# Second attention of a two-layer tower: two buffers for the loaded rows, loops of two steps, GpSimd's roots ahead of its bias addition

## The edit

`x` gets a second buffer, with a semaphore of its own for each, and a load now waits for the normalization of one step earlier. For this SyncE, ScalarE and VectorE run loops whose body holds two steps, so that the buffer is a constant in each; the number of turns is even, and one step more is written out behind the loop. TensorE and GpSimd keep loops of one step. In GpSimd's turn both roots now stand ahead of the bias addition. As the load no longer waits for the latest normalization, VectorE waits for `rstd1` before it overwrites `mv1`, and GpSimd waits for `normed` before it overwrites `rstd1` and `shift1`.

```diff
--- before.py
+++ after.py
@@ -63,6 +63,19 @@
         body(i)
     for i in range(count - ahead, count + behind):
         body(i)
+
+
+def pipelined_pairs(eng, body, count, ahead, behind):
+
+    first, last = behind + 1, count - ahead - (count - ahead - behind - 1) % 2
+    assert first % 2 == 0
+    for i in range(-ahead, first):
+        body(i, i % 2)
+    with eng.Fori(first // 2, last // 2) as g:
+        for k in range(2):
+            body(2 * g + k, k)
+    for i in range(last, count + behind):
+        body(i, i % 2)
 
 
 def paired(eng, body, count):
@@ -485,7 +498,7 @@
         def sb(name, shape, dt=F32):
             return ctx.enter_context(nc.sbuf_tensor("a1_" + name, shape, dt))
         wq, wk, wo, bqk, rows1, bound, thirds, ident = (held[n] for n in ("wq1", "wk1", "wo1", "b_qk1", "rows1", "bound", "thirds", "ident"))
-        x = sb("x", [T, GB, D]); xr = sb("xr", [T, GB, D]); xn = sb("xn", [T, GB, D]); xb = sb("xb", [T, GB, D]); xb2 = sb("xb2", [T, GB, D])
+        x = sb("x", [T, 2, GB, D]); xr = sb("xr", [T, GB, D]); xn = sb("xn", [T, GB, D]); xb = sb("xb", [T, GB, D]); xb2 = sb("xb2", [T, GB, D])
         stats1 = sb("stats1", [T, GB, 6]); mv1 = sb("mv1", [T, GB, 2]); ln1 = sb("ln1", [T, GB]); rstd1 = sb("rstd1", [T, GB]); shift1 = sb("shift1", [T, GB])
         stats2 = sb("stats2", [T, GB, 6]); mv2 = sb("mv2", [T, GB, 2]); ln2 = sb("ln2", [T, GB]); rstd2 = sb("rstd2", [T, GB])
         gate1 = sb("gate1", [T, 1]); gate2 = sb("gate2", [T, 1]); mhalf = sb("mhalf", [T, GB]); eps = sb("eps", [T, GB]); zero = sb("zero", [T, GB])
@@ -495,7 +508,7 @@
         ps = ctx.enter_context(nc.psum_tensor("a1_ps", [P, 8, 512], F32))
         ps_xT, ps_q, ps_k, ps_u, ps_sc = ps[:, 0, 0:W], ps[:, 1, 0:W], ps[:, 2, 0:W], ps[0:T, 3, :], ps[0:T, 4, 0:W]
         ps_AT, ps_out = ps[0:T, 5, 0:W], ps[0:T, 6, :]
-        s = ctx.enter_context(semaphores(nc, "a1_", """ready scaled x_in xr_in var1 rstd1 normed x_T x_Tc qk qk_c u u_c sc near_step max_step m_ready e_out
+        s = ctx.enter_context(semaphores(nc, "a1_", """ready scaled x_in0 x_in1 xr_in var1 rstd1 normed x_T x_Tc qk qk_c u u_c sc near_step max_step m_ready e_out
              recip_step third_step full_step A A_T A_Tc out xb_ready xb_moved res_ready var2 rstd2 y_ready beta_step gamma_step
              h_ready stored stat1_step stat2_step power1_step power2_step"""))
         rows_in = src.rearrange("(b t) c -> t b c", t=T)
@@ -507,18 +520,18 @@
         with nc.Block() as block:
             @block.sync
             def _(sp):
-                def body(i):
+                def body(i, k):
                     if has(i, 3):
 
-                        after(sp, s["normed"], i + 3)
-                        sp.dma_start(x[:, :, :], rows_in[:, bass.ds((i + 3) * GB, GB), :]).then_inc(s["x_in"], 16)
+                        after(sp, s["normed"], i + 2)
+                        sp.dma_start(x[:, 1 - k], rows_in[:, bass.ds((i + 3) * GB, GB), :]).then_inc(s[f"x_in{1 - k}"], 16)
                     if has(i, -1):
                         sp.wait_ge(s["h_ready"], i)
                         sp.dma_start(rows_h[:, bass.ds((i - 1) * GB, GB), :], h[:, :, :]).then_inc(s["stored"], 16)
                     if has(i, 0):
 
                         sp.dma_start(xr[:, :, :], rows_in[:, bass.ds(i * GB, GB), :]).then_inc(s["xr_in"], 16)
-                pipelined(sp, body, STEPS, 3, 1)
+                pipelined_pairs(sp, body, STEPS, 3, 1)
                 sp.wait_ge(s["stored"], 16 * STEPS)
 
             @block.gpsimd
@@ -541,14 +554,15 @@
 
                         after(pool, s["stored"], 16 * (i - 1))
                         nc.gpsimd.tensor_tensor(h[:, :, :], y[:, :, :], xr[:, :, :], ALU.add).then_inc(s["h_ready"], 1)
+                    if has(i, 0):
+                        power_rsqrt(nc, pool, s["power2_step"], s["var2"], i, rstd2[:, :], ln2[:, :], mv2[:, :, 1], mhalf[:, :], eps[:, :], s["rstd2"])
+                    if has(i, 3):
+                        after(pool, s["normed"], i + 3)
+                        power_and_shift(nc, pool, s["power1_step"], s["var1"], i + 3, rstd1[:, :], shift1[:, :], ln1[:, :], mv1, mhalf[:, :], eps[:, :], zero[:, :], s["rstd1"])
                     if has(i, 2):
                         pool.wait_ge(s["normed"], i + 3)
                         after(pool, s["xb_moved"], i + 2)
                         nc.gpsimd.tensor_tensor(xb[:, :, :], xn[:, :, :], per_image(rows1[:, 0, :], D), ALU.add).then_inc(s["xb_ready"], 1)
-                    if has(i, 0):
-                        power_rsqrt(nc, pool, s["power2_step"], s["var2"], i, rstd2[:, :], ln2[:, :], mv2[:, :, 1], mhalf[:, :], eps[:, :], s["rstd2"])
-                    if has(i, 3):
-                        power_and_shift(nc, pool, s["power1_step"], s["var1"], i + 3, rstd1[:, :], shift1[:, :], ln1[:, :], mv1, mhalf[:, :], eps[:, :], zero[:, :], s["rstd1"])
                 pipelined(pool, body, STEPS, 3, 1)
 
             @block.tensor
@@ -598,13 +612,13 @@
                 a.wait_ge(held["a1_in"], 112)
                 a.wait_ge(s["scaled"], 1)
 
-                def body(i):
+                def body(i, k):
                     if has(i, 2):
                         a.wait_ge(s["rstd1"], i + 3)
                         after(a, s["x_T"], i + 2)
                         after(a, s["xb_ready"], i + 2)
                         for g in range(GB):
-                            last = nc.scalar.activation(xn[:, g, :], x[:, g, :], ACT.Identity, bias=shift1[:, g:g + 1], scale=rstd1[:, g:g + 1])
+                            last = nc.scalar.activation(xn[:, g, :], x[:, k, g, :], ACT.Identity, bias=shift1[:, g:g + 1], scale=rstd1[:, g:g + 1])
                         last.then_inc(s["normed"], 1)
                     if has(i, 2):
                         a.wait_ge(s["x_T"], i + 3)
@@ -637,7 +651,7 @@
                         a.wait_ge(s["u"], i + 3)
                         after(a, s["out"], i + 2)
                         nc.scalar.activation(u[:, :, :].rearrange("p g c -> p (g c)"), ps_u, ACT.Copy).then_inc(s["u_c"], 1)
-                pipelined(a, body, STEPS, 3, 1)
+                pipelined_pairs(a, body, STEPS, 3, 1)
 
             @block.vector
             def _(v):
@@ -666,8 +680,9 @@
                         v.wait_ge(s["res_ready"], i + 1)
                         row_stats(nc, v, s["stat2_step"], i, gate2[:, :], res, stats2, mv2, s["var2"])
                     if has(i, 3):
-                        v.wait_ge(s["x_in"], 16 * i + 64)
-                        row_stats(nc, v, s["stat1_step"], i + 3, gate1[:, :], x, stats1, mv1, s["var1"])
+                        after(v, s["rstd1"], i + 3)
+                        v.wait_ge(s[f"x_in{1 - k}"], 8 * (i - k) + 32 + 16 * k)
+                        row_stats(nc, v, s["stat1_step"], i + 3, gate1[:, :], x[:, 1 - k], stats1, mv1, s["var1"])
                     if has(i, 1):
 
                         v.wait_ge(s["e_out"], i + 2)
@@ -690,7 +705,7 @@
                             last = nc.vector.tensor_scalar(y[:, g, :], res[:, g, :], mv2[:, g, 0:1], rstd2[:, g:g + 1], ALU.subtract, ALU.mult)
                         last.then_inc(s["y_ready"], 1)
 
-                pipelined(v, body, STEPS, 3, 1)
+                pipelined_pairs(v, body, STEPS, 3, 1)
 
 
 def attention_layout(i):
```

## The program it belongs to

```python
def _L1_attn_ref(x, Wq, bq, Wk, bk, Wo, bo, gamma, beta):
    FENETRES = (24, 168, 180)
    q = x @ Wq + bq
    k = x @ Wk + bk
    scores = jnp.einsum('btd,bsd->bts', q, k) / jnp.sqrt(jnp.float32(dk))
    dist = jnp.abs(t[:, None] - t[None, :])
    acc = jnp.zeros_like(x)
    for w in FENETRES:
        band = dist <= w // 2
        s = jnp.where(band[None, :, :], scores, jnp.float32(-1000000000.0))
        attn = jax.nn.softmax(s, axis=-1)
        acc = acc + jnp.einsum('bts,bsd->btd', attn, x)
    acc = acc / jnp.float32(len(FENETRES))
    out = acc @ Wo + bo
    res = x + out
    mu = jnp.mean(res, axis=-1, keepdims=True)
    var = jnp.mean(jnp.square(res - mu), axis=-1, keepdims=True)
    return (res - mu) * jax.lax.rsqrt(var + EPS) * gamma + beta

h = h + _L1_attn_ref(_layernorm(h, axis=-1), ...)
```

## Where the time went without the edit

| | before |
|---|---|
| time, median of 3 runs (lowest to highest), us | 3378.57 (3376.35 to 3380.63) |
| the profiled execution's own time, us | 3373.19 |
| its span in the profile, us | 3371.2 |
| VectorE (DVE) busy, whole span, us | 2459.4 (73%) |
| TensorE (PE) busy, us | 2209.4 (66%) |
| GpSimd (POOL) busy, us | 1732.6 (51%) |
| ScalarE (ACT) busy, us | 1691.5 (50%) |
| normalization `xn` of the second attention, first and last start, us | 1202.7 to 1560.3 |

### Its profile

The page is one execution under the profiler, slowest core; times in us unless marked ns, Lnnn a source line. Parts: engine busy times, 40 slices in busy tenths (PEclk is TensorE's granted clock), DMA queues, the critical chain, the costliest instruction groups (busy, mean ns, idle before and its releaser), DMA issues.

```text
span 3371.2 us, 86963 instructions
## 1 busy us (share of the span) xinstructions
PE 2209.4 (66%) x25233; PEld 1709.4 (51%) x25233; DVE 2459.4 (73%) x17722; ACT 1691.5 (50%) x4798; POOL 1732.6 (51%) x4170
## 2 busy tenths in 40 slices
PE   9997788588776646664565665656656656556564
PEld 3444666477766534453344544445444444444443
DVE  0002988657211157777799999999999999999997
ACT  0001333222011145554577777777677776777774
POOL 0001444233278846665455566655666555665554
PEclk9998766688688856665565566666666666666665
DMA  8772222321133311111000000000000000000000
GB/s 343 289 302 83 75 68 70 72 60 57 43 70 70 63 26 33 33 36 28 5 8 7 9 8 7 7 7 9 8 7 7 7 9 8 7 7 7 7 9 7
DMA packets 163834, 166.57 MB, mean 49 GB/s; under 512 B 42949, under 2 KB 148471, under 8 KB 159673
## 3 DMA queue, kind: packets, MB, share of 16 engines
q1 hardware_dynamic: 143393, 146.00, 13.1%
q0 software_dynamic: 17312, 17.92, 2.7%
q10 hardware_dynamic: 3064, 1.86, 0.2%
HBM read 130.51 MB, written 35.18 MB: 49 GB/s over the span
## 4 chain that ended last, share of the span: by engine, by line
DVE 27%; PE 16%; ACT 6%; issue 3%; POOL 0%; DVEq 0%; ACTq 0%; POOLq 0%
PE pr_ps L1497 7%; DVE pr_si L1738 6%; DVE pr_sw L1728 6%; DVE pr_oh_lo L1787 5%; DVE pr_sv L1733 4%; PE pr_ps L1449 4%; PE pr_ps L1506 4%; ACT pr_qs L1560 3%; DVE pr_w_hi L1791 2%; DVE pr_oh_hi L1785 1%; PE pr_ps L1450 1%; ACT pr_fi L1595 1%; DVE pr_w L1789 1%; ACT pr_hln L1547 1%; ACT pr_xT L1555 1%
## 5 line engine op out<-in xcount | busy, mean ns | idle before, releaser
L1497 PE MATMUL pr_ps<-pr_w_hi,pr_oh_lo 128*32 128x8 f16 x16640 | 269.0, 205 | 286.5 <-DVE pr_o L1804 268.5
L1497 PEld LDWEIGHTS pr_ps<-pr_w_hi,pr_oh_lo 128*32 128x32 f16 x16640 | 264.5, 158 | 297.8 <-DVE pr_w_hi L1791 284.3
L1619 ACT ACTIVATE pr_apart<-pr_lo,pr_minus 128x256 f16<-128x256 uint16 x780 | 317.4, 497 | 0.0
L1456 PE MATMUL pr_ps<-of_ident,pr_q 128*128 128x128 f32 x260 | 72.3, 434 | 351.4 <-ACT pr_q L1569 351.4
L148 PE MATMUL em_ps<-em_x,em_w 128*128 128x512 f32 x576 | 254.2, 600 | 7.4 <-DMA em_x<-in_x_main 7.4
L1464 PE MATMUL pr_ps<-pr_kblk,pr_qT 128*128 128x256 f32 x520 | 224.4, 606 | 29.6 <-ACT pr_qT L1575 29.6
L1456 PEld LDWEIGHTS pr_ps<-of_ident,pr_q 128*128 128x128 f32 x260 | 46.5, 217 | 375.9 <-issue 345.4
L1738 DVE FIND_INDEX8 pr_si<-pr_sv,pr_sw 128x8 uint32<-128x64 f32 x1040 | 203.4, 219 | 0.0
L1724 DVE FIND_INDEX8 pr_si<-pr_sv,pr_s 128x8 uint32<-128x64 f32 x1040 | 203.4, 219 | 0.0
L1728 DVE MATCH_REPLACE8 pr_sw<-pr_sv,pr_s 128x64 f32<-128x64 f32 x1040 | 202.4, 203 | 0.0
L186 DVE SCALAR_TENSOR_TENSOR em_tokT<-em_ps,em_bias,em_pos 128x512 f32<-128x512 f32 x16 | 12.0, 751 | 259.9 <-PE em_ps L137 251.9
(11 more groups left out here) (327 smaller groups left out, 7545.5 us busy)
## 6 DMA issues: line engine op xcount, KB each, us to landing
em_x<-in_x_main SPq DMA_DIRECT2D x16, 2560.0 KB, 13.6
em_x<-in_x_main SPq DMA_DIRECT2D x16, 1536.0 KB, 7.0
mx_w_e<-in_w_ffn SPq DMA_DIRECT2D x16, 578.0 KB, 4.0
a_x<-h SPq DMA_DIRECT2D x64, 130.0 KB
a_xr<-h SPq DMA_DIRECT2D x64, 130.0 KB
h<-a_h SPq DMA_DIRECT2D x64, 130.0 KB
em_x<-in_x_main SPq DMA_DIRECT2D x16, 512.0 KB, 3.8
h<-em_tok POOLq DMA_DIRECT2D x16, 260.0 KB, 9.9
```

Source lines behind the costliest of these rows:

```text
L1497: last = nc.tensor.matmul(ps_w[g * 32:(g + 1) * 32, u * HI * SPLIT:(u + 1) * HI * SPLIT], oh_lo[:, :, c], w_hi[:, :, :, c].rearrange("p a ...
L1619: last = nc.scalar.activation(apart[:, e - e0, :], lo[:, :], ACT.Abs, bias=minus[:, e:e + 1])
```

## On the chip

New time over old: 1.012, so slower.

| | before | after |
|---|---|---|
| time, median, us (lowest to highest) | 3377.89 (3376.35 to 3380.63) | 3419.06 (3414.28 to 3422.01) |
| ratio to before, 95% interval | | 1.012 (1.0102 to 1.0137) |
| span of the profiled execution, us | 3371.2 | 3418.2 |
| VectorE's minimum `near`, first to last start, us | 1209.9 to 1570.9 | 1215.5 to 1617.2 |
| one step, mean (that stretch / 31), us | 11.65 | 12.96 |

The stretch of the second attention grew from 361.0 to 401.7 us, by 40.7 of the 47.0 us between the two profiled spans. The first `near` comes 5.6 us later already; 4.8 us of this, by the first `xn` (1207.5 against 1202.7), come from the stages ahead, whose code is the same. The last layer starts 38.2 us behind the last `near`, before 36.8 us. So the loss lies in the step: 1.31 us, 31 times.

The account below looks back on a forecast made before the run. A ring through four engines, unshortened by the diff, bounds the second attention's step; at most 0.05 us a step, 32 times, 1.6 us, is won, code and early rows about cancelling: 3375 us, no change that counts, range 3355 to 3383.

Parts of the forecast that it names:

- ring of dependences: Second attention, 11.17 us step: reciprocal, A, TensorE's transpose and output matmul, ScalarE's copies, normalization, exponentials; the diff shortens no member.
- two waits of VectorE: Second attention: waits for load (1.25 us) and GpSimd's root (0.9 us) vanish, winning at most 0.05 us a step.
- the code of the loops: Two-step loops and one step written out cost a few microseconds at most; two rows in advance win as much.
- where the bias addition starts: GpSimd's output bias addition still waits for ScalarE's copy; roots done near the reciprocal, it starts at the same point.
- stalls A again: GpSimd's output bias addition again stalls A, one of whose four instructions takes up to 1.29 us instead of 0.28.
- the way to the other side: Strongest way to a loss: earlier y meets GpSimd's additions, A stalls longer, half a microsecond a step, 3394 us.
- it slides behind A: If the roots end later than thought, the bias addition moves behind A, winning up to 1 us a step, some 30.

## Looking back

### Why the prediction was wrong

**The main cause.** The change took 3419.06 us against 3377.89 because it put two additions of GpSimd, 1.32 and 1.25 us long and without a gap, on top of the four VectorE instructions that write A, the weights of the attention. An instruction of A that meets one of them takes 1.29 us instead of 0.27. Before, one of the four met an addition and A took 1.88 us; after, two did and it took 2.90. A lies on the ring of dependences that closes each step, and over the stage it grew by 29.6 of the 41 us by which the stage's stretch grew. The other 11 us are ScalarE's longer wait for TensorE's output matmul. With the beta addition alone put behind the multiplication by gamma, A was back at 1.88 us, that wait at 1.69 us a step (1.75 before), and the kernel at 3372.99 us, the time of before; with the bias addition held until A was written, A took 0.87 us and the kernel 3332.07.

**Neither part of the change does this by itself.** GpSimd's new order alone took 3348.31 us, 0.9% less than before. The second buffer with the loops of two steps alone took 3374.22, no change. They meet in one moment, the start of the bias addition. The new order makes it wait for the roots; a late load makes the roots late, and the addition starts 0.4 to 0.7 us behind A's first instruction, when most of A is through. The early load makes the roots early, the addition starts as soon as ScalarE's copy of the sum before it (`xb`) ends, 0.08 us behind A's first instruction, and the beta addition follows it. With the whole change kept and only the load made late again the kernel took 3346.03 us.

**Right: two waits of VectorE are worth nothing.** The prediction counted 0.05 us of the 2.15 us a step that VectorE waits for the load and the root, as the reciprocal has to wait for the exponentials anyway. After the change both waits were gone and VectorE waited 2.67 us for the exponentials instead; with beta put behind gamma both were gone as well, and the kernel took the time of before. It also set a few microseconds for the code of the loops against as much won by loading two rows ahead, both without a number of the profile; the second buffer and the loops alone took 3374.22 us against 3373.8, so together they came to nothing.

**Right: where the bias addition starts.** The prediction had the roots done near the reciprocal and the addition at the same point as before. It starts 1.29 us behind the reciprocal in both kernels (1402.64 and 1401.35; 1403.58 and 1402.29).

**Wrong: "stalls A again", as if the same.** This is the step that failed. The prediction had the bias addition stall A as much as before and so added nothing for A. It looked at when the addition starts and not at what comes behind it. In the order of before, small operations of the roots followed it (the first 0.20 us long), and A's last instructions passed beside them. With the roots moved ahead, the next operation of the turn, the beta addition, came at once. A's stall was taken as one addition long and was two: A took 2.90 us instead of 1.88.

**Wrong in size and place: the way to the other side.** As its strongest way to a loss the prediction gave a stall of y, and a longer one of A, half a microsecond a step and 3394 us. Y did not stall (1.10 us, 1.16 before); A alone grew by 1.02. To this came TensorE: ScalarE's wait for the output matmul went from 1.75 to 2.13 us a step, at a granted clock of 0.60 instead of 0.62. The prediction had no term for it. With the bias addition held until A was written, that wait was 1.31 us at a granted clock of 0.66. So it rose and fell with A's stall; whether the shorter step brings the clock, or the place of TensorE's work in it does, wasn't tried.

**Right, for another kernel: "it slides behind A".** The prediction said that late roots would win up to 1 us a step of A, some 30 us. The order alone, with its late load, won 25 us, and the late load put back into the change 28 us. That the size fits is partly luck: with the order alone A became 0.46 us a step shorter, and ScalarE's wait for the output matmul 0.26 us.

### What to carry to other kernels

A stall between two engines that work at the same time hangs on when each starts, so list what the other engine runs during every instruction of the ring, the operation behind the first one too, before moving anything in its queue. Starting work sooner off the critical path isn't free: here an earlier load made GpSimd ready at the worst moment. A wait that holds the side engine until the ring's instructions are through can be worth more than the idle time it adds.

### What the runs showed of the hardware

VectorE's `scalar_tensor_tensor` with both tensors in SBUF (65 x 65) took 0.27 us alone and up to 1.30 us beside a 65 x 512 `tensor_tensor` of GpSimd, and `tensor_scalar` on y, also SBUF to SBUF, four in 1.10 us alone and 3.02 to 3.04 us beside two of them. GpSimd's root on 65 x 4, 1.00 us long, stalled nothing: four of y beside it took 1.16 us. The addition of the residual, one input of which lies in PSUM, took 0.69 us beside GpSimd's addition for `h` (and 0.68 before, beside the multiplication by gamma), and never more than 0.69 in either kernel. GpSimd itself lost little: 1.32 us against 1.26.

The Trainium skill's page "SBUF — State Buffer", sections "SBUF: two separate sides" and "Who interferes with whom", says that a VectorE instruction with two SBUF inputs contends with a GpSimd instruction that reads SBUF, that the one that starts first has the shared interface for its whole length while the other is blocked, and that a VectorE instruction with at most one SBUF input outside the two-port modes doesn't contend. The trace agrees, with 0.27 and 1.29 us for A and 0.69 us for the residual. Y's `tensor_scalar` has one SBUF tensor as its input and stalled all the same, so by this rule it ran in a two-port mode, which no run here shows; and the root on 65 x 4 reads SBUF too and blocked nothing, which the rule as stated doesn't lead one to expect. What wasn't expected is how two such operations of GpSimd without a gap act on a row of short instructions: one instruction gets through at the seam, the next waits again (two of 1.28 and 1.30 us and two of 0.27 and 0.28 in one A).
